# Random-feature attention: inverse norms by Newton steps per group, normalising on ScalarE, and sums over key heads as accumulating transposes

## Time and profile before

| | us |
|---|---|
| median of 3 runs | 1131.56 (1130.89 to 1142.12) |
| profiled execution's own time | 1136.53 |
| its span | 1134.8 |
| TensorE matmul busy | 1031.0 (91%) |
| VectorE busy | 732.0 (65%) |
| ScalarE busy | 449.9 (40%) |
| Pool busy | 432.2 (38%) |

### The profile page before, as it was taken

The page is one execution under the profiler, slowest core; times in us unless marked ns, Lnnn a source line. Parts: engine busy times, 40 slices in busy tenths (PEclk is TensorE's granted clock), DMA queues, the critical chain, the costliest instruction groups (busy, mean ns, idle before and its releaser), DMA issues. The chain is left out here.

```text
span 1134.8 us, 18292 instructions
## 1 busy us (share of the span) xinstructions
PE 1031.0 (91%) x6327; PEld 846.3 (75%) x6327; DVE 732.0 (65%) x1755; ACT 449.9 (40%) x768; POOL 432.2 (38%) x473
## 2 busy tenths in 40 slices
PE   4889995889999999988999998999989998899997
PEld 3778884756666655567778886888878987788886
DVE  7935442899788876647454446765748978456654
ACT  4324331327576654525343322232335543232222
POOL 3046654228363721213466521000129987300000
PEclk8699998879899997897999998999998999999999
DMA  9124523300000010019452242000010120000000
GB/s 334 41 79 141 172 85 105 108 0 2 2 2 20 2 39 20 31 45 358 135 196 92 83 159 71 1 1 1 1 75 1 32 44 0 1 1 19 20 19 19
DMA packets 39340, 72.49 MB, mean 64 GB/s; under 512 B 10643, under 2 KB 28115, under 8 KB 38997
## 3 DMA queue, kind: packets, MB, share of 16 engines
q1 hardware_dynamic: 29460, 48.25, 12.6%
q0 software_dynamic: 7680, 20.98, 5.6%
q10 hardware_dynamic: 2112, 2.10, 0.5%
HBM read 47.04 MB, written 24.13 MB: 63 GB/s over the span
## 5 line engine op out<-in xcount | busy, mean ns | idle before, releaser
L2155 PE MATMUL ps<-xt,w 128*128 128x512 f32 x768 | 191.4, 399 | 4.1 <-PEq L406 2.7
L2155 PEld LDWEIGHTS ps<-xt,w 128*128 128x128 f32 x768 | 142.5, 191 | 33.6 <-DVE xt L161 4.4
L1835 DVE CUSTOM_DVE_ANT_0 ps<-ps,att_mask 128x128 f32<-128x128 f32 (+3 forms) x256 | 119.3, 517 | 27.8 <-PE ps L1384 27.6
L729 PE MATMUL ps<-moe_w,moe_narrow_xb 128*128 x480 | 126.4, 399 | 0.0
L2249 DVE TENSOR_TENSOR had_gated<-ps,had_sig 128x512 f32<-128x512 f32 x64 | 44.3, 692 | 109.2 <-ACT had_sig L2208 109.2
L127 POOL TENSOR_TENSOR var_eps<-bn,eps 128x4 f32<-128x4 f32 x24 | 7.8, 326 | 278.9 <-DVE bn L104 264.9
L1692 ACT ACTIVATE att_early_probs<-ps 128x384 f32<-128x384 f32 (+1 forms) x192 | 91.3, 528 | 52.1 <-PE ps L1399 51.3
L2208 ACT ACTIVATE had_sig<-ps 128x512 f32<-128x512 f32 x64 | 38.3, 598 | 185.5 <-PE ps L2155 185.5
L633 POOL DMA_INDIRECT made_rows<-moe_units_made,moe_index x80 | 80.5, 1006 | 78.4 <-ACT moe_units_made L856 65.9
L627 POOL DMA_INDIRECT moe_xs<-xn_rows,moe_index x80 | 79.3, 992 | 76.0 <-DVE moe_index L1028 44.1
L729 PEld LDWEIGHTS ps<-moe_w,moe_narrow_xb 128*128 128x128 f32 x480 | 91.0, 190 | 20.1
(11 more groups left out here) (286 smaller groups left out, 2267.6 us busy)
## 6 DMA issues: line engine op xcount, KB each, us to landing
moe_w<-in_moe SPq DMA_DIRECT2D x16, 768.0 KB, 8.3
back<-made_rows SPq DMA_DIRECT2D x16, 512.0 KB, 5.9
x<-x_turned SPq DMA_DIRECT2D x8, 512.0 KB, 7.8
low_weights<-moe_w SPq DMA_DIRECT2D x4, 768.0 KB, 3.7
moe_w<-low_weights SPq DMA_DIRECT2D x4, 768.0 KB, 16.1
x<-in_x SPq DMA_DIRECT2D x4, 512.0 KB, 5.5
xn_rows<-moe_wide_xn SPq DMA_DIRECT2D x4, 512.0 KB, 10.4
moe_narrow_later<-in_w SPq DMA_DIRECT2D x4, 512.0 KB, 4.0
```

The source lines that it names most:

```text
L729: last = nc.tensor.matmul(h_bank(j, i), xb[a][:, j % 2, i, k, :], weight(c), start=False, stop=(k == KC - 1 and c == 1))
L1835: last = nc.vector.tensor_tensor_reduce(g.ps[:, a, col:col + n], g.ps[:, a, col:col + n], mask[:, SEQ - n:SEQ], -1.0, 3.0e38, ALU.add, ALU ...
L2155: last = nc.tensor.matmul(g.ps[:, bank(n, half), :], w[a][:, k, c * P:(c + 1) * P], xt[low][:, b % 2, k, :], start=(k == 0 and q == 0), st ...
```

```diff
 (Pool)
-            def inverse(t):
-                pool.wait_ge(clamped, t + 1)
-                if t >= 4:
-                    pool.wait_ge(turns_done, t - 3)
-                nc.gpsimd.tensor_tensor(inv_norm[:, t % 4, :], norm2[:, t % 4, :], g.neg_half[:, 0:QKH], ALU.pow) \
-                    .then_inc(inv_done, 1)
+            def first_guess(gr):
+                pool.wait_ge(clamped, gr + 1)
+                if gr >= 2:
+                    pool.wait_ge(turns_done, BT * (gr - 1))
+                n2, y = norm2[:, gr % 2, :], inv_norm[:, gr % 2, :]
+                nc.gpsimd.tensor_scalar(minus_half[:, :], n2, -0.5, None, ALU.mult)
+                nc.gpsimd.tensor_scalar(y.bitcast(I32), n2.bitcast(I32), -0.5, float(0x5F3759DF), ALU.mult, ALU.add) \
+                    .then_inc(newton, 1)
+
+            def newton_round(gr, r):
+                y, n = inv_norm[:, gr % 2, :], NEWTON * gr + 1 + 4 * r
+                after(n)
+                nc.gpsimd.tensor_tensor(guess[:, :], y, y, ALU.mult).then_inc(newton, 1)
+                after(n + 1)
+                nc.gpsimd.tensor_tensor(guess[:, :], guess[:, :], minus_half[:, :], ALU.mult).then_inc(newton, 1)
+                after(n + 2)
+                nc.gpsimd.tensor_scalar(guess[:, :], guess[:, :], 1.5, None, ALU.add).then_inc(newton, 1)
+                after(n + 3)
+                nc.gpsimd.tensor_tensor(y, y, guess[:, :], ALU.mult).then_inc(inv_done if r == 2 else newton, 1)
...
             for s in STEPS:
                 gr, a = front(s)
-                if is_tile(s + 3):
-                    inverse(s + 3)
+                group, part = (s + BT) // BT, (s + BT) % BT
                 if is_tile(s + 2):
                     differences(s + 2)
+                if 0 <= group < GROUPS and part == 0:
+                    first_guess(group)
+                    newton_round(group, 0)
                 if a == 0 and gr:
                     norm.rstd(pool, gr)
+                    nc.gpsimd.tensor_scalar(minus_mean[:, gr % 2, :], g.bn2[:, norm.slot(gr), :, 0], -1.0, None, ALU.mult) \
+                        .then_inc(mean_done, 1)
+                if 0 <= group < GROUPS and part == 1:
+                    newton_round(group, 1)
+                    newton_round(group, 2)
...
 (TensorE)
             def tile(t):
...
-                bank = 2 + t % 3
-                if t >= 3:
-                    pe.wait_ge(turns_done, t - 2)
+                bank = 2 + t % 2
+                if t >= 2:
+                    pe.wait_ge(turns_done, t - 1)
...
+            def heads(gr):
+                pe.wait_ge(squared, QK * (gr + 1))
+                if gr:
+                    pe.wait_ge(clamped, gr)
+                for i in range(BT):
+                    for c in range(QK):
+                        at = i * QKH + c * (P // HD)
+                        last = nc.tensor.matmul(g.ps[:, NORMS, at:at + P // HD], squares[:, c, i * P:(i + 1) * P],
+                                                head_ones[:, :], start=True, stop=True, skip_group_check=True)
+                last.then_inc(heads_ps, 1)
...
             def gather(t):
...
-                for k in range(HKV):
-                    last = nc.tensor.matmul(g.ps[:, 5 + t % 2, 0:D], g.ident[:, :],
-                                            wv_prod[:, t % 2, k, :, :].rearrange("p h d -> p (h d)"),
-                                            start=(k == 0), stop=(k == HKV - 1))
+                for half in range(KC):
+                    for k in range(HKV):
+                        mine = wv_prod[:, t % 2, k, half * (H // 2):(half + 1) * (H // 2), :]
+                        last = nc.tensor.matmul(g.ps[:, 5 + t % 2, half * P:(half + 1) * P],
+                                                mine.rearrange("p h d -> p (h d)"), g.ident[:, :], is_transpose=True,
+                                                start=(k == 0), stop=(k == HKV - 1), skip_group_check=True)
                 last.then_inc(ctx_ps, 1)
+
+            def turn_back(t):
+                pe.wait_ge(turned_out, t + 1)
+                for half in range(KC):
+                    last = nc.tensor.transpose(g.ps[:, 5 + t % 2, D + half * P:D + (half + 1) * P],
+                                               turned[:, t % 2, half, :], g.ident[:, :])
+                last.then_inc(back_ps, 1)
 
             for s in STEPS:
                 gr, a = front(s)
-                if (a == 0 or gr is None) and is_tile(s - 1):
-                    gather(s - 1)
                 mine, piece = values_of(s)
+                if piece == 2:
+                    turn_values(mine)
                 if a == 2 and gr:
                     turn(gr)
-                if piece == 2:
-                    turn_values(mine)
+                elif a == 3:
+                    for c in range(QK):
+                        project(gr, c)
+                if is_tile(s - 1):
+                    gather(s - 1)
                 if is_tile(s + 4):
                     tile(s + 4)
...
                 elif a == 3:
-                    for c in range(QK):
-                        project(gr, c)
-                if a and is_tile(s - 1):
-                    gather(s - 1)
+                    heads(gr)
+                if is_tile(s - 2):
+                    turn_back(s - 2)
...
 (ScalarE)
+            def centre(gr):
+                act.wait_ge(mean_done, gr)
+                if gr >= norm.slots:
+                    act.wait_ge(norm.turned, gr - norm.slots + 1)
+                q = norm.slot(gr)
+                for i in range(BT):
+                    last = nc.scalar.activation(norm.xn()[:, q, i, :], x_tile(gr)(i), ACT.Identity,
+                                                bias=minus_mean[:, gr % 2, i:i + 1])
+                last.then_inc(centred, 1)
+                act.wait_ge(norm.rstd_done, gr + 1)
+                act.wait_ge(centred, gr)
+                for i in range(BT):
+                    last = nc.scalar.activation(norm.xn()[:, q, i, :], norm.xn()[:, q, i, :], ACT.Copy,
+                                                scale=g.rstd[:, q, i:i + 1])
+                last.then_inc(norm.xn_done, 1)
+
+            def out_turned(t):
+                act.wait_ge(ctx_ps, t + 1)
+                if t >= 2:
+                    act.wait_ge(back_ps, t - 1)
+                nc.scalar.activation(turned[:, t % 2, :, :].rearrange("p k n -> p (k n)"), g.ps[:, 5 + t % 2, 0:D], ACT.Copy) \
+                    .then_inc(turned_out, 1)
...
             for s in STEPS:
                 gr, a = front(s)
+                if is_tile(s - 3):
+                    out_of_psum(s - 3)
                 if is_tile(s + 1):
                     half_sines(s + 1)
                     half_squares(s + 1)
...
                 if is_tile(s - 2):
-                    out_of_psum(s - 2)
+                    out_turned(s - 2)
                 if piece == 2:
                     values(mine)
+                if a == 1 and gr:
+                    centre(gr)
...
 (VectorE)
             for s in STEPS:
                 gr, a = front(s)
-                if is_tile(s + 3):
-                    clamp(s + 3)
+                group, part = (s + BT) // BT, (s + BT) % BT
+                if 0 <= group < GROUPS and part == 0:
+                    clamp(group)
...
-                elif a == 1 and gr:
-                    norm.normalise(dve, gr, x_tile(gr))
```

More of the change, by code:

```diff
@@ L2319, in features_stage @@
     N2 = QK * ANG
-    V0 = 256
+    NORMS = 4
     GROUPS = BATCH
@@ L2337, in features_stage @@
         squares = sb("squares", [P, QK, SEQ])
[L2338 to L2341, removed]
+        norm2 = sb("norm2", [P, 2, BT * QKH])
+        minus_half = sb("minus_half", [P, BT * QKH])
+        guess = sb("guess", [P, BT * QKH])
+        inv_norm = sb("inv_norm", [P, 2, BT * QKH])
+        minus_mean = sb("minus_mean", [P, 2, BT])
+        turns = sb("turns", [P, QKH, HALF])
+        whole = sb("whole", [P, QKH, HALF])
         rest = sb("rest", [P, 2, QKH, HALF])
         apart = sb("apart", [P, 3, HKV, H, HALF])
-        sums = sb("sums", [P, 2, HKV, H])
+        sums = sb("sums", [P, HKV, H])
         v = sb("v", [P, 8, HKV, HD])
@@ L2347, in features_stage @@
         wv_prod = sb("wv_prod", [P, 2, HKV, H, HD])
+        turned = sb("turned", [P, 2, KC, P])
         context = sb("context", [P, H, TILES, HD])
@@ L2351, in features_stage @@
         proj_ps, roped, squared = sem("proj_ps"), sem("roped"), sem("squared")
-        tile_ps, clamped, inv_done = sem("tile_ps"), sem("clamped"), sem("inv_done")
+        tile_ps, heads_ps, clamped, inv_done = sem("tile_ps"), sem("heads_ps"), sem("clamped"), sem("inv_done")
+        newton, mean_done, centred = sem("newton"), sem("mean_done"), sem("centred")
+        turned_out, back_ps = sem("turned_out"), sem("back_ps")
         v_ps, v_biased, v_back, v_out = sem("v_ps"), sem("v_biased"), sem("v_back"), sem("v_out")
@@ L2388, in _, with after @@
         def _(pool):
-            def inverse(t):
```

(67 more changed lines are left out.)

## The result

The kernel became slower: 1152.15 us (median of 10 runs, 1147.26 to 1157.61) against 1131.50 us, a ratio of 1.0164 with a 95% interval of 1.0133 to 1.0196, which is 18.5 us more (20.7 us by the medians). The profiled execution took 1156.72 us, its span is 1155.0 us.

What follows compares the result with a forecast made beforehand. VectorE was to set the pace behind the last front, at about 5.0 us per tile with its waits for Pool's differences. 1131.6 - 7 (behind the last front) + 1 (three fronts) = 1125.6 us; predicted 1125.5 us, 8 in 10 between 1116 and 1133 us.

Steps and rivals of the forecast that it cites:

- Pool would be far from its limit, and nobody would wait for it: Behind the last front: four powers per group (16.7 us of Pool) give way to some 5 us, leaving Pool far from limit.
- The roots would take 5 us: On Pool, per group: thirteen short elementwise steps at 0.4 us each, some 5 us, replace four powers.
- 1 us lost in three fronts: In the three fronts: later normalising cancels the gains of VectorE's dropped normalising and the shorter gather; 1 us lost in all.
- ScalarE's normalising makes the front 3 us late: In the fronts: ScalarE centres and scales in 3 us, so turned tile, copy and VectorE's low half come some 3 us later.
- VectorE sets the pace behind the last front, 5.0 us per tile: From 920.3 us: VectorE, busy 4.4 us per tile, also waits for Pool's late differences, about 5.0 us per tile.
- 7 us had been counted: From 920.3 us: six full and two short tiles take some 38 us instead of 44; with a shorter last gather, 7 us saved.
- The turned gather saves 1.3 us of TensorE per tile: On TensorE: 16 passes of 3.70 us become 16 transposes, about 2.1 us, plus 0.3 us to turn back; 1.3 us less.
- The strongest way to slower: ScalarE's late normalising stalls three fronts 3 us more each, last-front gain vanishes: 1141 us; slower by over 1% had chance 0.07.
- The single buffers: Behind the last front, in the slower case: with Pool's short steps between VectorE's own, they take the gain away.

## Why the prediction was wrong

The prediction was 1125.5 us, a small gain, with a range of 1116 to 1133 us. The measured time was 1152.15 us, 18.5 us more than before by the ratio. The main cause is the norms' half of the change: squared norms, clamp and inverse roots taken once per group of four tiles. Put into the old kernel by itself, it gave 1150.8 us against 1132.1 us, the whole loss. It makes VectorE wait for Pool at the head of each group. In the changed kernel the waits for the roots are 30.9 us in all, where they had been 2.8 us; with this half alone they are 15.3 us, and 6.5 us more go to the rstd of the fronts, which Pool makes behind a Newton round.

- **Pool would be far from its limit, and nobody would wait for it.** This step failed: the sum had no term for VectorE's wait for the roots. It compared sums over a group (16.7 us of powers against some 5 us of short operations) and not what stands between the clamp and the first angles that need the result. The sum did fall, but the work was bunched. In the changed kernel Pool is idle 8.6 us ahead of a group and then busy 16.7 us without a gap (two differences, the front's rstd, the roots of four tiles), while VectorE has only 10.7 us of work ahead of the group's angles. VectorE waits 8.3 us there, and 30.9 us in four groups, where it waited 2.8 us in all before. Powers per tile had spread the same kind of work over the steps, each a step ahead of its use.
- **The roots would take 5 us.** Mis-sized. They are fourteen operations, not thirteen, and in each of the last three groups 4.8 + 3.7 = 8.5 us; 2 us of it is one operation that started during VectorE's product, in two of them a step of 0.45 us that took 2.4 us. That the burst sets the pace was shown by leaving two of three Newton rounds out: 3.7 us less per group gave 1139.7 us, 12.4 us less by the medians. Doing all of Newton first, ahead of the differences, gave 1154.0 us: the waits for roots fell from 30.9 to 7.1 us and came back as waits for sines (12.4 us) and for the front (14.9 us). So the amount of Pool work in two steps counts, and this other order of it gained nothing.
- **The clamp of the norms.** Left out of the sum, and no loss by itself. The norms of a group were placed behind projections, gather and angles on TensorE, and their clamp at the head of VectorE's next step; in one group VectorE waited 4.5 us there, but in all it waited 9.8 us for norms against 12.1 us before.
- **1 us lost in three fronts.** From the differences of tile 2 to those of tile 6 the old kernel took 28.5 us and the changed one 37.1 us, from tile 6 to tile 10 29.6 and 34.6 us. At the differences of tile 10 it was 16.5 us late.
- **ScalarE's normalising makes the front 3 us late.** That it costs time was right, the size was not. With norms per tile and the old order, turned gather and ScalarE's normalising still gave 1142.5 us against 1133.1 us, 9 us. This was not split between the two, but the gather had no effect where it was tried alone. In the full change, with VectorE normalising again, the kernel took 1146.3 us, 6 us less by the medians, and the intervals overlap.
- **VectorE sets the pace behind the last front, 5.0 us per tile.** Right for the tiles after the group's head: 4.94 us, against 6.45 us before. But the last group has a head too and waited 8.1 us there, so that from its third tile to the last the kernel took 32.2 us against 29.5 us: no gain, where 7 us had been counted.
- **The turned gather saves 1.3 us of TensorE per tile.** About right in duration at the full clock (1.9 us in place of 3.7 us, plus 0.4 us of turning back); at a granted clock of 0.52 one took 3.65 us. It was worth nothing in time: with the old gather put back, 1151.3 us.
- **The strongest way to slower** was named as ScalarE's late normalising and Pool's short steps between VectorE's own, 1141 us. It had ScalarE's normalising, the lesser cause, and it had Pool's short steps only as what takes a gain away, not as something that VectorE waits for in every group. The single buffers that it also named cost nothing visible: VectorE is idle at most 0.2 us in all ahead of the operations that use them. Its time is 11 us short.

TensorE's granted clock was 0.80 and 0.85 in stretches where it had been 1.00; TensorE had less to do and waited more. The clock is not what cost the time: in three windows from 862 to 951 us it was 0.77, 0.88 and 0.89 both with the old gather put back and with one Newton round, and these kernels took 1151.3 and 1139.7 us; the changed kernel, at 0.76, 0.80 and 0.85, took 1152.2 us.

Two things stay open: why the two parts of the loss, 19 and 9 us by themselves, do not add up in the full change, and what TensorE's new order costs in it.

## What to carry to other kernels

Work that is batched to save operations becomes a burst: price it by what its engine must do between the moment its input is complete and the first use of its result, with everything else queued there, and not by the sum over a group. Moving it within the queue did not help here, where all that the queue held was due at the same time. And where two delays meet at one place, undoing either alone shows little; put one half of a change alone into the old kernel to see its price, and check in the trace that the halves left do not collide.

## What the runs showed of the hardware

- A Pool operation that reads SBUF and starts while VectorE multiplies two SBUF tensors is held until that one ends. A Newton step of 0.45 us took 2.38 us, a power of 4.17 us took 6.20 us, and the differences of 2.35 us took 4.35 us when they started 0.16 us behind the product of 2.28 us. The Trainium skill, "SBUF — State Buffer", section "SBUF: two separate sides", says that the two engines share a pair of ports as an exclusive lock, taken also by a VectorE operation with two SBUF inputs against a Pool operation that reads SBUF, and that the one that starts first keeps the other out. For Pool operations that start behind the product, the trace agrees.
- A power that started 0.1 us ahead of the product did not pay: 4.21 us at 865.67 us, with the product at 865.78 us (norms per tile, VectorE normalising), against the 6.20 us above, where a negated mean of 0.29 us had pushed it behind. So 0.3 us of extra work ahead of the product cost 2 us. Nor did the power hold the product back, which took 2.33 us against 2.28 us elsewhere. In this direction the measurement differs from the rule, and it decides.
- Pool's power takes longer with more elements: 1.04 us for 128 x 4 and 4.17 us for 128 x 24, while a multiplication of 128 x 96 takes 0.39 us.
- ScalarE needs 1.7 us for four tiles of 128 x 256 in SBUF, and had to pass twice, 3.5 us from first start to end; VectorE does both in one pass, 1.4 us.
